# Graph network stack: one 512-column message product behind the query product, in place of two 256-column halves around it

### What is the reference?

```python
kj = k[src] + e
vj = v[src] + e
alpha = jnp.einsum('ehc,ehc->eh', q[dst], kj) / jnp.sqrt(C)
amax = jax.ops.segment_max(alpha, dst, num_segments=n)
p = jnp.exp(alpha - amax[dst])
denom = jax.ops.segment_sum(p, dst, num_segments=n)
w = p / denom[dst]
msg = (vj * w[..., None]).reshape(-1, H * C)
out = jax.ops.segment_sum(msg, dst, num_segments=n)
```

### What was edited?

In the passes with four heads, the messages of a group were made in two VectorE products: tiles 0 and 1 before the query product, tiles 2 and 3 after it. Now one product of all four tiles stands after the query product. The first pass, which always took its messages there, is as before.

```diff
                     if 0 <= s - 1 - LAG < NG:
                         add_sums(s - 1 - LAG)
-                    if L3 and 0 <= s + 1 - LAG < NG:
-                        messages(s + 1 - LAG, 0, TPG // 2)
                     if L3 and s < NG:
                         products(s)
                     if r in FIRST and 0 <= c < NCH:
                         FIRST[r](c)
                     if 0 <= s + 1 - LAG < NG:
-                        messages(s + 1 - LAG, TPG // 2 if L3 else 0, TPG)
+                        messages(s + 1 - LAG, 0, TPG)
```

### Where does the old version spend its time?

How to read it: one execution, slowest core, us unless ns; L and a number is a source line. 1 busy time by engine, 2 the same in 40 slices (tenths; PEclk the granted TensorE clock), 3 DMA queues, 4 the chain that set the end, 5 groups by cost and what they waited for, 6 DMA issues and landing times.

```text
span 4373.3 us, 52346 instructions
## 1 busy us (share of the span) xinstructions
PE 2772.5 (63%) x15364; PEld 2066.4 (47%) x15364; DVE 2080.3 (48%) x4427; ACT 1555.8 (36%) x3919; POOL 2378.9 (54%) x2449
## 2 busy tenths in 40 slices
PE   3168777882333356787767777547677673666667
PEld 2056555642232343555535555335555553555555
DVE  5034334542222245565545666335556562555557
ACT  2044444540000033333343333234445422454443
POOL 1745555116666636666466665345666634666663
PEclk9986667885555567898878899567778785888777
DMA  4322222131111112222122221344555525455551
GB/s 87 69 56 60 59 58 61 27 126 49 46 47 48 45 54 53 52 54 53 39 74 53 53 54 39 94 129 136 143 145 142 142 65 138 134 147 144 140 140 42
DMA packets 351657, 360.74 MB, mean 82 GB/s; under 512 B 125199, under 2 KB 274390, under 8 KB 351382
## 3 DMA queue, kind: packets, MB, share of 16 engines
q0 software_dynamic: 89600, 211.77, 18.5%
q1 hardware_dynamic: 255638, 143.69, 12.7%
q10 hardware_dynamic: 6148, 1.93, 0.3%
HBM read 327.08 MB, written 30.26 MB: 82 GB/s over the span
## 4 chain that ended last, share of the span: by engine, by line
PE 39%; another core or an unknown queue 23%; DVE 16%; issue 14%; ACT 3%; SPq 2%; DMA 1%; DVEq 1%; ACTq 0%; POOL 0%; POOLq 0%
PE QX L1368 19%; PE NU L1368 12%; PE MTB L1368 6%; DVE sums_transposed L834 4%; DVE extra_sums_transposed L834 2%; DVE gathered_rows L834 2%; SPq L436 1%; DVE query_key_products L834 1%; DVE messages L834 1%; PE MID L1368 1%; DVE scan_scores L981 1%; DVE messages L1008 1%; ACT window_distance L698 1%; ACTq L601 0%
## 5 line engine op out<-in xcount | busy, mean ns | idle before, releaser
L532 POOL DMA_INDIRECT gathered_rows<-key_value_rows,src_index x832 | 841.2, 1011 | 614.6 <-DVE messages L834 330.7
L834 DVE TENSOR_TENSOR sums_transposed<-sums_transposed,NU 128x512 f32 x624 | 425.6, 682 | 1164.4 <-remote 804.9
L549 POOL DMA_INDIRECT gathered_rows<-gcn_rows,src_index x720 | 682.9, 949 | 472.7 <-issue 195.4
L1368 PE MATMUL NU<-gathered_rows 128*128 128x128 f32 x2496 | 451.8, 318 | 492.9 <-DVE sums_transposed L834 369.3
L1368 PEld LDWEIGHTS NU<-gathered_rows 128*128 128x128 f32 x2496 | 416.7, 226 | 533.6 <-DVE sums_transposed L834 397.5
L532 POOL DMA_INDIRECT gathered_rows<-gat_rows,src_index x416 | 397.6, 956 | 391.8 <-DVE messages L1008 192.7
L1368 PE MATMUL MTB<-edge_node_onehot,edge_factors 128*8 128x128 f32 (+1 forms) x2496 | 461.2, 317 | 220.8 <-DVE extra_sums_transposed L834 189.6
L549 POOL DMA_INDIRECT gathered_rows<-relation_rows,src_relation_index x416 | 397.1, 955 | 209.9 <-issue 120.1
L1368 PE MATMUL NU<-edge_node_onehot,messages 128*128 128x128 f32 x2496 | 491.7, 328 | 28.2 <-issue 27.9
L794 ACT ACTIVATE gathered_rows<-iota_window,dst_in_window_by_edge 128x128 f32<-128x128 f32 x832 | 265.1, 389 | 613.0 <-remote 422.3
L1368 PEld LDWEIGHTS NU<-edge_node_onehot,messages 128*128 128x128 f32 x2496 | 444.7, 238 | 49.2 <-issue 38.3
(11 more groups left out here) (294 smaller groups left out, 4378.0 us busy)
## 6 DMA issues: line engine op xcount, KB each, us to landing
query_window<-query_rows SPq DMA_DIRECT2D x832, 66.0 KB
dst_in_window_row<-dst_in_window SPq DMA_DIRECT2D x156, 256.0 KB
gathered_rows<-key_value_rows,src_index POOLq DMA_INDIRECT x832
relation_rows<-gathered_rows SPq DMA_DIRECT2D x25, 512.0 KB
gathered_rows<-gcn_rows,src_index POOLq DMA_INDIRECT x720
dst_in_window_row<-src_place_and_block SPq DMA_DIRECT2D x28, 256.0 KB
gathered_rows<-gat_rows,src_index POOLq DMA_INDIRECT x416
query_window<-gat_target_scores SPq DMA_DIRECT2D x416, 2.0 KB
```

What stands on the lines that cost most here:

```text
L532: pool.indirect_dma_start(out=rows_of(a, s)[:, t, :], out_offset=None, in_=a["table"], in_offset=bass.IndirectOffsetOnAxis(ap=srcI[:, TPG ...
L549: pool.indirect_dma_start(out=linear_rows(p["k"], k)[:, t, :], out_offset=None, in_=p["table"], in_offset=bass.IndirectOffsetOnAxis(ap=p[" ...
L834: return dve.tensor_tensor(o, x, y, op)
L1368: return pe.matmul(o, l, r, start=start, stop=stop)
```

### How fast was the old version?

| what | value |
|---|---|
| median of three runs | 3620.5 us |
| span of the profiled execution | 4373.3 us |
| TensorE matmul busy | 2772.5 us (63%) |
| GpSimd busy | 2378.9 us (54%) |
| VectorE busy | 2080.3 us (48%) |
| ScalarE busy | 1555.8 us (36%) |
| gathers of key and value rows (both passes) | 832, mean 1011 ns |

### What was predicted before the run?

The prediction took no one engine to bound both passes. It counted 5 to 8 us of VectorE's 15 us saving and little from the earlier query product, giving 3612 us, range 3585 to 3638.

### Faster or slower?

Run time went down by 0.76%.

The kernel after takes 3591.0 us (median of four, 3584.9 to 3603.2), the kernel before in the same comparison 3622.3 us (3610.6 to 3624.6): a ratio of 0.9924, 95% interval 0.9905 to 0.9942, so 0.76% or 31 us faster.

What follows compares the result with a forecast made beforehand.

Steps and rivals of the forecast that it cites:

- No one engine is busy throughout in the two passes: Both passes: GpSimd, at about 1.01 + 0.3 us a gather, waits 165.5 us of the second for messages; VectorE waits for TensorE.
- VectorE rid of 0.07 us of work a group: Message products in 208 groups: one instruction fewer each, 15 us over both passes, of which 5 to 8 us count.
- The query product 0.34 us sooner: VectorE's step where QX is ready: ScalarE's copy and one-hot matrices follow sooner, up to 71 us, little expected.
- The slower case: Groups with late QX: slots and node sums about 0.27 us later; about 3648 us if half of 208 groups paid.

### Why the time moved as it did, and where the prediction stood

The main cause: in the last two passes GpSimd issues 832 gathers back to back and nothing else sets the pace, and a message product with two inputs in SBUF makes a gather that meets it wait until the product has ended: the gather ends about 0.82 us after it, where an unheld one takes 0.945 us in all. The change took the half product away from the place where it met gathers most, and the gathers fell from 854.1 to 816.4 us, 37.7 us, while the profiled span fell by 36.2 us and the timed median by 31 us (3622.3 to 3591.0). With the second operand read from PSUM no gather took longer than 1.08 us (up to 2.03 us after the change), and the kernel took 3550.8 us in the new order and 3556.6 us in the old one, with passes of equal length; so in the passes the order matters only through the gathers.

The Trainium skill, page "SBUF — State Buffer", section "Who interferes with whom", states that a VectorE instruction with two SBUF inputs contends with a GpSimd instruction that reads SBUF, since its second input comes over an interface that the two share. This trace agrees: a gather takes its index column from SBUF, and its mean fell from 1027 to 946 ns when the second input came from PSUM. The same section reports that a tensor-by-tensor product did not stall a DMA in its probe, and infers that the making of descriptors needs the write side alone; for these indirect gathers the measurement decides: they are held, and end 0.82 us after the product. Whether the reading of the index column or the making of the descriptors waits is not shown.

Point by point:

- The predicted time was 3612 us in a range of 3585 to 3638; the measured 3591 lies in the range. The gain forecast was about 8 us, the measured one 31 us. The likeliest case given, 0.61 for a change of no more than 0.5% either way, did not come; faster by over 0.5% had 0.22.
- "No one engine is busy throughout in the two passes", with GpSimd waiting 165.5 us of one pass for messages. This step failed. The waits came from a profiled execution of 4373 us; in a second profile of the same kernel, 3619 us long, GpSimd waits 6.4 us for messages in both passes together, and a row of gathers without a break sets the time. A profile a fifth longer than the timed runs was read for what paces the kernel.
- VectorE rid of 0.07 us of work a group, 15 us over both passes, of which 5 to 8 us were to reach the time. The pitches were right (0.60 us for 512 columns, before and after), but the term doesn't show in the passes: with the second operand from PSUM, so that no product holds a gather, the old order of 416 halves and the new one of 208 products have passes of 1124.5 and 1125.6 us. One product of 512 columns set ahead of the query product saved the same instruction and took 3640.3 us, 0.7% more than before.
- The query product 0.34 us sooner, worth up to 71 us and expected to bring little: little it was, as the two orders with the operand from PSUM have passes of the same length. VectorE's idle ahead of the query products ends in both kernels mostly with a gather's landing (180.1 us before, 178.0 after), not with TensorE.
- The slower case, in which the whole message product comes late because it stands behind a query product that waits for TensorE's spread query rows (QX): waits of the query product for TensorE were 27 us before and 34 us after over both passes, but no ring slot was waited for, so nothing of it reached the time.
- What the sum lacked altogether is the length of a gather, a duration taken as fixed at 1.01 us. It is 0.945 us when let alone; the rest was held time, and that is what the change moved. The right direction, and with it a time inside the range, came out of the wrong terms: that was luck.

What the change itself consists of can be taken apart: with the two halves both put behind the query product and not merged, the kernel took 3573.4 us (3611.7 us for the kernel before beside it), no slower than with the merged product; the gathers summed to 813.7 us against 816.4. So the move out of the place behind the additions brings the gain and the merging brings none.

### What carries over to other kernels?

Where GpSimd's gathers pace a stage, look at the spread of their durations and not only at their mean: a median of 946 ns with a maximum of 1874 (the second profile of before) says that something holds some of them, and the VectorE instructions across the long ones say what. A VectorE product with both inputs in SBUF that is under way when a gather starts costs the gather the rest of the product's time, so its place in the step, or one operand in PSUM, can be worth more than its own length (here 61 us of 3618 with the operand in PSUM, in a kernel whose messages are thereby changed). Compare the profile's span with the timed runs before reading its waits.

### What was not expected of the hardware?

A product behind the additions to the running sums holds gathers that began well before it; one behind the query product mostly doesn't. In the second profile of before, all 61 first halves that stand directly between the additions and the query product and start 0.1 to 0.5 us after a gather have that gather held, and so have all 59 products that stand behind the additions and start so in the kernel with the whole product ahead of the query product (3640.3 us). After the change, of 37 products between the query product and the head sums that start so, 6 have. The hold reaches back into the second addition (that of the extra sums): where the place 0.125 us behind a gather's start falls 0.2 us or more into that addition, the gather is held in 68 of 68 cases before and 56 of 56 with the whole product ahead; where it falls in the first 0.07 us of that addition (13 cases in the two runs) or in the addition before it (202 cases), none is. The additions read SBUF and PSUM, as does the query product, though in the other order, and the second addition covers 8 partitions only. Which of this reaches back was not tried and stays open.

The gather can also come first. After the change, 17 message products start less than 0.05 us before or up to 0.06 us after a gather; 10 of these gathers are not held, and the products then last up to 752 ns instead of 678.
